# An audio tower on one core: queries by one product over 374 columns, with the normed input kept in a second order

## The chip, the cores and the metric

The kernel runs on 1 core of one Trainium2 chip. The metric is the device time of one execution in microseconds (us). Before the change it is 1549.77 us, the median of 3 runs (1549.43 to 1549.98).

## What is computed

64 sequences of 375 frames with 128 features each go through three stages. The first mixes and pools frames (374 of them are used, which gives 187 tokens a sequence), the second is attention with 8 heads whose queries are x Q_h with no key projection, the third is a shared feed-forward layer plus one expert of eight for each token.

```python
z0 = tanh(|core[0]| * X * X)
for i in range(4):
    X = tanh(X @ W_in[i] + b_in[i])
    z = |core[i + 1]| * X * X
    z_list.append(tanh(z @ W_out[i] + b_out[i]))
h = mean of the five, then the mean of each two frames
xn = layernorm(h)
scores = einsum('bnd,hde,bme->bhnm', xn, Q, xn)     # Q: 8 x 128 x 128
h = h + (softmax(scores) @ xn) @ V                  # V: 8 x 128 x 16
h = h + experts(layernorm(h)) + gelu(layernorm(h) @ sw1.T) @ sw2.T
```

## The kernel before

Two sequences form a pair, 374 token columns. There are 32 pairs, all in fp32. The attention part is a software pipeline written out by hand: iteration `it` (from -2 to 33, from 4 on as a loop of two iterations a turn) works on pair a = it + 2 (mixer), b = it + 1 (layer norm and queries), c = it (scores and softmax), d = it - 1 (weighted sums, second norm) and e = it - 2 (routing). Each iteration has 12 steps, n = 0 to 11, and every engine has its own list of what it does in which step (`step` in the block of that engine); the engines meet only through semaphores. After the loop come the shared layer and the 101 tiles of the experts.

The mixer of a pair is 16 units u = 0 to 15 (L1048): a product of 374 columns on TensorE into one bank, then a tanh on ScalarE (L643). Units of the inner kind are squared by GpSimd (L532) for the pairs from 2 on, and the outer units read the squares. Unit 8 stands at the head of step 6, unit 9 at its end, unit 10 in step 7 and unit 11 in step 8.

The normed input of pair b is transposed by TensorE at the end of step 5 (`normed_T`) and copied by ScalarE in step 6, behind the tanh of unit 8, into `xnT` (L670, semaphore `xnT_ok`). `xnT` holds the 374 tokens in order; sequence 0 is 128 main columns and 59 tails, sequence 1 is 59 tails and 128 main columns, so that the mains of both lie 246 columns apart (`mains_of`) and the two tails lie side by side (`tails_of`).

`queries` (L1088 to L1100) makes the queries of head j, with j = 0 at the end of step 6, then one a step (two in step 9), and j = 7 in step 0 of the next iteration. A head is two products: the mains, 256 columns (L1098), and the tails, 118 (L1099). Even heads lie main first, odd ones tail first. All go through one bank, `b_ps`, so each waits until VectorE has copied the one before out of it (`qx_copy`, L815, semaphore `qx_ok`). The pairs 0 and 31 (`alone`) transpose one step later and use a second bank for heads 1, 3 and 5.

VectorE's list around the change: at the end of step 5 `place_rows` (L849 to L861); at the head of step 6 the copy of transposed probabilities `pT` (L897), then the row maxima of scores 6 (`neg_max`, L902), then `qx_copy` of query 0. ScalarE's exponentials of step n (L678) wait for those maxima; in step 6 they stand between the copy of xnT and the tanh of unit 9. TensorE's scores of step n wait for the exponentials of step n - 2.

Every matrix product in fp32 shows as two matmul instructions in the trace, each with its own weight load.

Of the kernel before, what the change touches and what calls it, by code (L numbers as in the profile page):

```python
# [44 lines left out]
TOK = FRAMES // 2  # L45
PAIRS = BATCH // 2
HALF = TOK
COLS = 2 * HALF
RT = -(-COLS // 128)
PADDED = RT * 128  # L50
M1 = TOK - 128
TAILS = 2 * M1
MAIN2 = 128 + TAILS
# [32 lines left out]
def wait(eng, sem, count):  # L86

    if not (isinstance(count, int) and count <= 0):
        eng.wait_ge(sem, count)
# [56 lines left out]
def runs(pair):  # L146

    return not isinstance(pair, int) or 0 <= pair < PAIRS


def tower(nc, xT, w_in, b_in, w_out, b_out, core, q_w, v_w, gate_w, w1, w3, w2, sw1, sw2, out):
    ctx = ExitStack()
    with ctx:
        def sb(name, shape, dt=F32):
            return ctx.enter_context(nc.sbuf_tensor(name, shape, dt))
# [12 lines left out]
        q_sb = sb("q_sb", [128, HEADS, D])  # L168
# [29 lines left out]
        ve1 = sb("ve1", [128, RT])  # L198
        rstd1 = sb("rstd1", [128, RT])
        xn = sb("xn", [128, RT, D])  # L200
        xnT = [sb(f"xnT{i}", [128, 2 * MAIN2]) for i in range(2)]
        QX = HEADS * COLS
        qx = [wide[:, i * QX:i * QX + QX].rearrange("p (i b n) -> p i b n", i=HEADS // 2, b=2) for i in range(2)]
        xv = [sb(f"xv{i}", [128, 2, HEADS, VW]) for i in range(2)]
# [91 lines left out]
        def query_bank(b, j):  # L296

            if j not in (1, 3, 5) or not alone(b):
                return b_ps
            return pT1_ps if b == 0 else mix_ps  # L300

        def alone(b):

            return isinstance(b, int) and b in (0, PAIRS - 1)
# [21 lines left out]
        def tails_of(cols):  # L326

            return cols[:, 128:MAIN2]
# [5 lines left out]
        def mains_of(cols):  # L334

            return cols.rearrange("p (b n) -> p b n", b=2)[:, :, 0:128]

        def probs_T_bank(n):
# [9 lines left out]
            "filled", "dummy_rows",  # L348
            "gp_const", "dve_const", "core_ready",
            "xin_loaded", "x_squared", "mix_mm", "mix_act", "z0_act", "squared", "z_added", "pooled_ok",  # L350
            "hT_tr", "h_out", "stat1", "mean1", "var1_eps", "rstd1_ok", "xn_ok", "xn_tr", "xnT_ok",
            "qx_mm", "qx_ok", "xv_mm", "xv_ok", "h_kept",
            "score_mm", "max_ok", "exp_ok", "pT_tr", "pTA_ok", "pTB_ok", "pv_mm", "oT_ok", "oT_tr",
            "rden_ok", "attn_ok", "h2_ok", "stat2", "mean2", "var2_eps", "rstd2_ok", "xn2_ok",
# [388 lines left out]
        def _(dve):  # L743
# [59 lines left out]
            def pool(b, h):  # L803

                wait(dve, s["z_added"], b * 8 + 6 + h + 1)
                if h == 0:
# [2 lines left out]
                dve.tensor_tensor(pooled[:, h * HALF:h * HALF + TOK], pairs[:, :, 0], pairs[:, :, 1],  # L809
                                  ALU.add).then_inc(s["pooled_ok"], 1)  # L810

            def qx_copy(b, j, p):
                wait(dve, s["qx_mm"], b * 8 + j + 1)
                src = query_bank(b, j)[:, 0:COLS].rearrange("p (b n) -> p b n", b=2)
                dve.tensor_copy(qx[p][:, j // 2, :, HALF * (j % 2):HALF * (j % 2) + HALF], src).then_inc(s["qx_ok"], 1)  # L815
# [58 lines left out]
            def add_shared(k):  # L874

                y = ysh_ps[k % 2]
                dve.wait_ge(base_in[k % BASES], (k // BASES + 1) * 16)
                dve.wait_ge(s["ysh_mm"], k + 1)
                if k < DENSE - 1:
                    sums, part = base[k % BASES], y[:, 0:PADDED].rearrange("p (t n) -> p t n", t=RT)  # L880
                else:
                    sums, part = base[k % BASES][0:LAST, 0, :], y[0:LAST, 0:D]
                dve.tensor_tensor(sums, sums, part, ALU.add).then_inc(s["base_ok"], 1)

            def step(it, par):
                a, b, c, d, e = it + 2, it + 1, it, it - 1, it - 2
                for n in range(STEPS):
                    hp, m = divmod(n, 3)
                    q, two = (d, 3) if hp == 0 else (c, hp - 1)
                    if m == 0 and squared_by_dve(a):  # L890
                        square(a, hp, 0)
                        square(a, hp, 1)
                    if isinstance(it, int) and (it, n) in ADDED:
                        add_shared(ADDED.index((it, n)))
                    if m == 0 and runs(q):
                        wait(dve, s["pT_tr"], (q * 4 + two) * 3 + 1)
                        dve.tensor_copy(pT0[:, 2 * two:2 * two + 2, 0, :],  # L897
                                        probs_T_bank(3 * two)[:, 0:COLS].rearrange("p (h n) -> p h n", h=2))\
                           .then_inc(s["pTA_ok"], 1)
                    if runs(c):  # L900
                        wait(dve, s["score_mm"], c * STEPS + n + 1)
                        dve.tensor_reduce(neg_max[0:score_rows(n), n % 4, :], scores_in(c, n), AX.X, ALU.max, negate=True)\  # L902
                           .then_inc(s["max_ok"], 1)
                    if n == 1 and runs(e):
                        wait(dve, s["gate_mm"], e + 1)
                        dve.tensor_copy(logits[:, :, :], d_ps[:, 0:RT * E].rearrange("p (t e) -> p t e", t=RT))\
                           .then_inc(s["logits_ok"], 1)
                    if n == 0 and runs(c):
                        qx_copy(c, 7, par)
                    if n == 1 and runs(b):  # L910
                        pool(b, 0)
                        pool(b, 1)
                    if n == 1 and runs(c):
                        values_copy(c, par)
                    if n == 2 and runs(e):
                        choose(e)
                    if n == 3 and runs(b):
                        wait(dve, s["h_out"], b + 1)
                        layernorm([h_raw[:, t, :] for t in range(RT)], st1, mv1, "stat1", "mean1", b)
                    if n == 3 and runs(d):  # L920
                        merge(d, 0, 1 - par)
                    if n == 4 and runs(d):

                        wait(dve, s["pv_mm"], d * 2 + 2)
                        weighted_copy(1)
                    if n == 4 and runs(b):
                        wait(dve, s["rstd1_ok"], b + 1)
                        for t in range(RT):
                            dve.tensor_scalar(xn[:, t, :], h_raw[:, t, :], mv1[:, t, 0:1], rstd1[:, t:t + 1],
                                              ALU.subtract, ALU.mult).then_inc(s["xn_ok"], 1)  # L930
                    if n == 5 and runs(e):
                        place_rows(e, par)
                    if n >= 6 and runs(b):
                        qx_copy(b, n - 6 + (n > 9), 1 - par)
                    if n == 7 and runs(d):
                        merge(d, 1, 1 - par)
                    if n == 7 and runs(d):
                        wait(dve, s["h2_ok"], d * 2 + 2)
                        layernorm([h2[1 - par][:, t, :] for t in range(RT)], st2, mv2, "stat2", "mean2", d)
                    if n == 9 and runs(d):  # L940
                        wait(dve, s["rstd2_ok"], d + 1)
                        wait(dve, scattered[1 - par], (d - 1 + par) * (RT * 8))
                        for t in range(RT):
                            dve.tensor_scalar(rows[1 - par][:, t, 0:D], h2[1 - par][:, t, :], mv2[:, t, 0:1],
                                              rstd2[:, t:t + 1], ALU.subtract, ALU.mult).then_inc(s["xn2_ok"], 1)
                    if n == 9 and runs(b):
                        qx_copy(b, 4, 1 - par)
                    if n == 10 and runs(c):

                        wait(dve, s["pv_mm"], c * 2 + 1)  # L950
                        weighted_copy(0)
                    if n == 11 and runs(d):
                        wait(dve, s["xn2_tr"], d + 1)
                        wait(dve, s["xn2T_stored"], d * 16)
                        dve.tensor_copy(xn2T[:, :], d_ps[:, 0:PADDED]).then_inc(s["xn2T_ok"], 1)
# [4 lines left out]
            n = 0  # L960
# [84 lines left out]
        def _(pe):  # L1045
# [41 lines left out]
            def queries(b, j, p):  # L1087
                if j == 0:  # L1088
                    wait(pe, s["xnT_ok"], b + 1)
                    if isinstance(b, int) and b == 0:  # L1090
                        pe.wait_ge(s["attn_weights"], 48)
                else:
                    wait(pe, s["qx_ok"], b * 8 + j - (1 if alone(b) and j < 7 else 0))
                    if isinstance(b, int) and b == PAIRS - 1 and j == 1:
                        pe.wait_ge(s["mix_act"], PAIRS * 16)
                out = query_bank(b, j)[:, 0:COLS].rearrange("p (b n) -> p b n", b=2)
                tail, main = (128, 0) if j % 2 == 0 else (0, M1)
                pe.matmul(out[:, :, main:main + 128], q_sb[:, j, :], mains_of(xnT[p][:, :]), start=True, stop=True)  # L1098
                pe.matmul(out[:, :, tail:tail + M1], q_sb[:, j, :],  # L1099
                          tails_of(xnT[p]).rearrange("p (b n) -> p b n", b=2), start=True, stop=True)\  # L1100
                  .then_inc(s["qx_mm"], 1)

            def values(c, p):

# [272 lines left out]
```

## Time and profile before

| what | us |
|---|---|
| median of 3 runs | 1549.77 |
| the profiled execution | 1549.68 |
| its span | 1547.9 |
| PE busy | 1519.9 |
| PEld busy | 1280.6 |
| DVE busy | 1015.9 |
| ACT busy | 931.2 |
| POOL busy | 867.4 |

The span is that of the profiled execution from its first to its last instruction. PE is TensorE's matmul side and PEld its weight loads, DVE is VectorE, ACT is ScalarE, POOL is GpSimd. The granted clock of TensorE is 0.998 of full speed over the span.

### The profile page before, as it was taken

The page shows a single profiled execution, that of the slowest core. Times are in us where ns is not written, and L with a number is a line of the kernel's source. Part 1 is how long each engine was busy: PE and PEld are TensorE (multiplying, and loading weights), DVE is VectorE, ACT ScalarE, POOL GpSimd, SP SyncE. Part 2 cuts the span into 40 slices and gives each one's busy share as a digit, 9 for nine tenths or more (in the row PEclk, how much of TensorE's full clock was granted, in tenths as well). Part 3 has the DMA queues.
Part 4 walks back from the last instruction along what each step waited for, and adds up shares of the span by engine and source line. Part 5 has one row for each costly group of instructions (what it writes and reads, how often), then busy time and mean ns, then how long its engine had stood idle before and what let it go on. Part 6 is the DMA issues. An engine that isn't in the chain of part 4 may idle for free.

```text
span 1547.9 us, 39518 instructions
## 1 busy us (share of the span) xinstructions
PE 1519.9 (98%) x11309; PEld 1280.6 (83%) x11310; DVE 1015.9 (66%) x2935; ACT 931.2 (60%) x2131; POOL 867.4 (56%) x1079
## 2 busy tenths in 40 slices
PE   6999999999999999999999999999999999999997
PEld 2788888888888888888888888888787799999997
DVE  4567777677777777777677777678411147777775
ACT  4666666666666666666666666665433345555553
POOL 4555666665666665666665666662220026666665
PEclk9999999999999999999999999999999999999999
DMA  3001000011000011000011000001374423333332
GB/s 128 11 21 36 26 27 27 27 36 35 25 25 27 27 36 35 25 25 27 25 38 35 25 25 27 26 30 52 116 218 126 111 57 46 48 48 47 48 47 28
DMA packets 88128, 71.57 MB, mean 46 GB/s; under 512 B 10112, under 2 KB 79744, under 8 KB 87936
## 3 DMA queue, kind: packets, MB, share of 16 engines
q1 hardware_dynamic: 69616, 57.48, 12.9%
q0 software_dynamic: 17872, 13.01, 5.8%
q8 instruction: 35, 0.57, 0.2%
q10 hardware_dynamic: 576, 0.27, 0.1%
q14 instruction: 29, 0.24, 0.1%
HBM read 39.28 MB, written 32.10 MB: 46 GB/s over the span
## 4 chain that ended last, share of the span: by engine, by line
PE 96%; DVE 2%; ACT 1%; issue 0%; DMA 0%; POOL 0%; POOLq 0%; SPq 0%; ACTq 0%; DVEq 0%
PE side_ps L1066 16%; PE score_ps L1130 15%; PE side_ps L1098 7%; PE bank L1313 6%; PE score_ps L1313 6%; PE bank L1217 5%; PE bank L1150 5%; PE bank L1066 5%; PE side_ps L1099 3%; PE bank L1168 3%; PE bank L1325 3%; PE side_ps L1325 3%; PE score_ps L1201 3%; PE side_ps L1201 3%; PE bank L1172 3%; PE bank L1151 2%
## 5 line engine op out<-in xcount | busy, mean ns | idle before, releaser
L532 POOL TENSOR_TENSOR sq<-xl 128x374 f32<-128x374 f32 x240 | 194.4, 810 | 209.6 <-ACT xl L643 209.1
L1130 PE MATMUL score_ps<-xnT,wide 128*128 128x187 f32 x1512 | 305.2, 324 | 0.0
L902 DVE TENSOR_REDUCE neg_max<-score_ps 128x2 f32<-128x374 f32 x378 | 204.9, 542 | 133.0 <-PE score_ps L1130 123.9
L1130 PEld LDWEIGHTS score_ps<-xnT,wide 128*128 128x128 f32 x1512 | 244.3, 188 | 38.8 <-issue 0.6
L815 DVE COPY wide<-side_ps 128x374 f32<-128x374 f32 x253 | 138.2, 546 | 120.0 <-PE side_ps L1099 114.0
L643 ACT ACTIVATE xl<-side_ps,b_in_sb 128x374 f32<-128x374 f32 x248 | 142.0, 573 | 105.6 <-PE side_ps L1066 102.6
L580 POOL TENSOR_TENSOR z_sum<-z_sum,z 128x374 f32<-128x374 f32 x192 | 186.3, 994 | 12.9 <-ACT z L643 12.8
L678 ACT ACTIVATE wide<-score_ps,neg_max 128x187 f32<-128x187 f32 x378 | 136.5, 414 | 44.2 <-DVE neg_max L902 44.0
L615 POOL DMA_INDIRECT out_rows<-h_raw,tile_ids x76 | 118.9, 1564 | 78.4 <-DVE h_raw L1034 65.1
L1066 PE MATMUL side_ps<-xl,w_in_sb 128*128 128x374 f32 x372 | 155.0, 498 | 0.1
L1098 PE MATMUL side_ps<-xnT,q_sb 128*128 128x256 f32 x506 | 151.2, 380 | 0.6 <-ACT xnT L670 0.6
L678 ACT ACTIVATE prob<-score_ps,neg_max 128x187 f32<-128x187 f32 (+1 forms) x378 | 136.2, 414 | 22.4 <-DVE neg_max L902 22.3
L609 POOL CAST tile_ids<-z 128x1 int32<-128x1 f32 x101 | 77.1, 763 | 125.9 <-DMA z<-sorted_rows 101.2
L536 POOL DMA_INDIRECT sorted_rows<-rows,place_i x96 | 102.3, 1066 | 79.2 <-DVE place_i L861 44.7
L653 ACT ACTIVATE pT<-bank 128x374 f32<-128x374 f32 x128 | 62.2, 486 | 101.8 <-PE bank L1151 101.7
L1098 PEld LDWEIGHTS side_ps<-xnT,q_sb 128*128 128x128 f32 x506 | 89.0, 190 | 31.7 <-ACT xnT L670 0.8
L1066 PE MATMUL side_ps<-sq,w_out_c 128*128 128x374 f32 x256 | 105.7, 495 | 4.1 <-DVE sq L801 2.7
L1313 PE MATMUL bank<-xn,up_w 128*128 128x128 f32 x808 | 106.8, 275 | 0.0
L1099 PEld LDWEIGHTS side_ps<-xnT,q_sb 128*128 128x128 f32 x506 | 95.6, 189 | 13.5
L1313 PE MATMUL score_ps<-xn,up_w 128*128 128x128 f32 x808 | 106.7, 275 | 0.0
L643 ACT ACTIVATE z<-bank,b_out_sb 128x374 f32<-128x374 f32 x128 | 73.2, 572 | 55.4 <-PE bank L1066 55.2
L1066 PE MATMUL bank<-sq,w_out_c 128*128 128x374 f32 x256 | 102.2, 481 | 0.6 <-DVE sq L801 0.6
(179 smaller groups left out, 3392.6 us busy)
## 6 DMA issues: line engine op xcount, KB each, us to landing
xin<-in_xT SPq DMA_DIRECT2D x31, 374.0 KB, 3.1
z<-sorted_rows SPq DMA_DIRECT2D x101, 66.0 KB, 1.8
xn2T_store<-xn2T SPq DMA_DIRECT2D x32, 187.0 KB, 2.9
sq<-xn2T_store SPq DMA_DIRECT2D x31, 192.0 KB, 2.5
h_store<-rows SPq DMA_DIRECT2D x32, 128.0 KB
wide<-in_w SPq DMA_DIRECT2D x16, 256.0 KB, 3.8
w_sb<-in_w SPq DMA_DIRECT2D x1, 2048.0 KB, 9.4
h_store<-rows SPq DMA_DIRECT2D x32, 59.0 KB
```

The source lines that it names most:

```text
L532: gp.tensor_tensor(sq[i][:, h, :], xl[i][:, h, :], xl[i][:, h, :], ALU.mult).then_inc(s["squared"], 1)
L580: gp.tensor_tensor(z_sum[:, h, :], left[:, h, :], right[:, h, :], ALU.add)\
L615: gp.indirect_dma_start(out, bass.IndirectOffsetOnAxis(ap=tile_ids[n % RES][:, :], axis=0), res[n % RES][:, :], None, bounds_check=ROWS - ...
L643: act.activation(dst[:, h, :], mix_bank(a, u)[:, 0:FRAMES], ACT.Tanh, bias=bias[:, i:i + 1])\
L678: e = act.activation(prob[hp % 2][0:score_rows(n), row, half * HALF:half * HALF + TOK], scores_in(c, n)[:, t, :], ACT.Exp, bias=neg_max[0: ...
L815: dve.tensor_copy(qx[p][:, j // 2, :, HALF * (j % 2):HALF * (j % 2) + HALF], src).then_inc(s["qx_ok"], 1)
L902: dve.tensor_reduce(neg_max[0:score_rows(n), n % 4, :], scores_in(c, n), AX.X, ALU.max, negate=True)\
L1066: pe.matmul(mix_bank(a, u)[:, 0:FRAMES], w[:, i, :], rhs[:, h, :], start=True, stop=True)\
L1098: pe.matmul(out[:, :, main:main + 128], q_sb[:, j, :], mains_of(xnT[p][:, :]), start=True, stop=True)
L1099: pe.matmul(out[:, :, tail:tail + M1], q_sb[:, j, :], tails_of(xnT[p]).rearrange("p (b n) -> p b n", b=2), start=True, stop=True)\
L1130: v = pe.matmul(out[:, t, :], q, xnT[p][:, half * HALF:half * HALF + TOK], start=True, stop=True)
L1313: m = pe.matmul(up_ps[2 * i + n % 2][:, c * 128:c * 128 + 128], up_w[n % SLOTS][:, i, c * 128:c * 128 + 128], xgT[n % 2][:, :], start=True ...
```

## The change

The buffer of xnT grows from 492 to 748 columns and `xnT` becomes a window that starts at its column 187. A new function of VectorE makes three copies inside it: the tails and the mains of sequence 0 ahead of the window, and the tails of sequence 1 behind its mains. With them both orders, main first and tail first, can be read as two stretches of 187 columns. The function stands at the head of step 6 (for pairs 0 and 31 later in step 6) and waits for `xnT_ok`. Heads 1 to 7 become one product of 374 columns each, behind a second wait for `xnT_twice`. Head 0 stays as two products.

```diff
-        xnT = [sb(f"xnT{i}", [128, 2 * MAIN2]) for i in range(2)]
+        xnT_all = [sb(f"xnT{i}", [128, 2 * COLS]) for i in range(2)]
+        xnT = [x[:, TOK:TOK + 2 * MAIN2] for x in xnT_all]
...
+            def turned_copies(b, p):
+
+                wait(dve, s["xnT_ok"], b + 1)
+                x = xnT[p]
+                dve.tensor_copy(xnT_all[p][:, 0:M1], x[:, 128:TOK])
+                dve.tensor_copy(xnT_all[p][:, M1:TOK], x[:, 0:128])
+                dve.tensor_copy(x[:, COLS:COLS + M1], x[:, TOK:MAIN2]).then_inc(s["xnT_twice"], 1)
+
...
+                    if n == 6 and runs(b) and not alone(b):
+                        turned_copies(b, 1 - par)
                     if m == 0 and runs(q):
                         wait(dve, s["pT_tr"], (q * 4 + two) * 3 + 1)
...
+                    if n == 6 and alone(b):
+                        turned_copies(b, 1 - par)
                     if n >= 6 and runs(b):
                         qx_copy(b, n - 6 + (n > 9), 1 - par)
...
-                out = query_bank(b, j)[:, 0:COLS].rearrange("p (b n) -> p b n", b=2)
-                tail, main = (128, 0) if j % 2 == 0 else (0, M1)
-                pe.matmul(out[:, :, main:main + 128], q_sb[:, j, :], mains_of(xnT[p][:, :]), start=True, stop=True)
-                pe.matmul(out[:, :, tail:tail + M1], q_sb[:, j, :],
-                          tails_of(xnT[p]).rearrange("p (b n) -> p b n", b=2), start=True, stop=True)\
-                  .then_inc(s["qx_mm"], 1)
+                if j == 0:
+                    out = query_bank(b, j)[:, 0:COLS].rearrange("p (b n) -> p b n", b=2)
+                    pe.matmul(out[:, :, 0:128], q_sb[:, j, :], mains_of(xnT[p][:, :]), start=True, stop=True)
+                    pe.matmul(out[:, :, 128:TOK], q_sb[:, j, :],
+                              tails_of(xnT[p]).rearrange("p (b n) -> p b n", b=2), start=True, stop=True)\
+                      .then_inc(s["qx_mm"], 1)
+                    return
+                wait(pe, s["xnT_twice"], b + 1)
+                tokens = (xnT[p].rearrange("p (b n) -> p b n", b=2) if j % 2 == 0 else
+                          xnT_all[p][:, :].rearrange("p (b n) -> p b n", b=2))[:, :, 0:TOK]
+                pe.matmul(query_bank(b, j)[:, 0:COLS].rearrange("p (b n) -> p b n", b=2), q_sb[:, j, :], tokens,
+                          start=True, stop=True).then_inc(s["qx_mm"], 1)
```

## Rows read from the trace of the kernel before

**Rows 1.** The page, the chain that ended last, its shares by engine.
```profile
PE 96%; DVE 2%; ACT 1%; issue 0%; DMA 0%; POOL 0%; POOLq 0%; SPq 0%; ACTq 0%; DVEq 0%
```

**Rows 2.** Table by window: busy us of each engine (instructions), clock, DMA share, GB/s.
```profile
100.00:900.00 800.00, 800.00 (x5868) 653.07 (x5870) 586.26 (x1830) 538.38 (x1279) 517.06 (x650) 1.00 0.10 29
```

**Rows 3.** Timeline of TensorE, steps 6 and 7: start us, us, engine, line, operation, tiles.
```profile
623.97 0.80 PE L1066 MATMUL side_ps<-xl,w_in_sb 128*128 128x374 f32 x2
624.61 0.80 PE L1130 MATMUL score_ps<-xnT,wide 128*128 128x187 f32 x4
...
625.57 0.79 PE L1066 MATMUL side_ps<-xl,w_in_sb 128*128 128x374 f32 x2
626.20 0.59 PE L1098 MATMUL side_ps<-xnT,q_sb 128*128 128x256 f32 x2
626.64 0.38 PE L1099 MATMUL side_ps<-xnT,q_sb 128*128 128x118 f32 x2
626.85 0.80 PE L1130 MATMUL score_ps<-xnT,wide 128*118 128x187 f32 x4
...
627.81 0.60 PE L1098 MATMUL side_ps<-xnT,q_sb 128*128 128x256 f32 x2
...
628.46 0.80 PE L1066 MATMUL side_ps<-sq,w_out_c 128*128 128x374 f32 x2
```

**Rows 4.** Timeline of ScalarE, step 6; in brackets the idle time before.
```profile
624.81 0.57 ACT L643 ACTIVATE xl<-side_ps,b_in_sb 128x374 f32<-128x374 f32 x1
625.28 0.47 ACT L670 ACTIVATE xnT<-side_ps 128x374 f32<-128x374 f32 x1
626.03 0.73 ACT L678 ACTIVATE wide<-score_ps,neg_max 128x187 f32<-128x187 f32 x2 [0.27 <-DVE neg_max L902]
626.64 0.57 ACT L643 ACTIVATE xl<-side_ps,b_in_sb 128x374 f32<-128x374 f32 x1
```

**Rows 5.** Timeline of VectorE, steps 5 and 6.
```profile
622.90 0.55 DVE L902 TENSOR_REDUCE neg_max<-score_ps 128x2 f32<-128x374 f32 x1 [0.27 <-PE score_ps L1130]
623.36 0.17 DVE L849 TENSOR_TENSOR place<-bank,next_place 128x24 f32<-128x24 f32 x1
...
625.45 0.55 DVE L902 TENSOR_REDUCE neg_max<-score_ps 128x2 f32<-128x374 f32 x1 [0.68 <-PE score_ps L1130]
627.05 0.55 DVE L815 COPY wide<-side_ps 128x374 f32<-128x374 f32 x1 [1.06 <-PE side_ps L1099]
```

**Rows 6.** Timeline of GpSimd, step 6.
```profile
625.46 0.81 POOL L532 TENSOR_TENSOR sq<-xl 128x374 f32<-128x374 f32 x1 [0.31 <-ACT xl L643]
```

**Rows 7.** Timeline one iteration earlier; then lines by themselves: ns min/median/max, starts.
```profile
590.99 0.98 DVE L861 TENSOR_TENSOR place_i<-place_f,pad_far 128x3 int32<-128x3 f32 x1
591.89 0.53 DVE L897 COPY pT<-bank 128x374 f32<-128x374 f32 x1
...
590.97 0.98 POOL L580 TENSOR_TENSOR z_sum<-z 128x374 f32<-128x374 f32 x1 [0.37 <-ACT z L643]
...
L861 DVE TENSOR_TENSOR place_i<-place_f,pad_far x32: 160/163/982, 126.1 to 1117.4; 128x3 int32<-128x3 f32 x32
...
L944 DVE TENSOR_SCALAR rows<-rows,mv,rstd x96: 330/382/1017, 103.0 to 1103.8; 128x128 f32<-128x128 f32 x96
...
L1012 DVE COPY up_w<-wide x101: 426/427/529, 1255.7 to 1531.9; 128x512 f32 x101
```

**Rows 8.** Lines by form (busy us, mean ns), and VectorE's timeline in steps 3 and 4.
```profile
L778 DVE BATCH_NORM_AGGREGATE mv<-st 128x2 f32<-128x6 f32 x192 | 20.0, 160 | 5.5
...
619.15 0.31 DVE L778 BATCH_NORM_AGGREGATE mv<-st 128x2 f32<-128x6 f32 x3
...
621.77 0.85 DVE L929 TENSOR_SCALAR xn<-h_raw,mv,rstd 128x128 f32<-128x128 f32 x3
```

**Rows 9.** Timeline near the start, where a query waits for VectorE's copy.
```profile
43.45 0.54 DVE L815 COPY wide<-bank 128x374 f32<-128x374 f32 x1
...
44.05 0.70 PE L1098 MATMUL bank<-xnT,q_sb 128*128 128x256 f32 x2 [1.06 <-DVE wide L815]
```

More of the change, by code:

```diff
@@ L350, in tower @@
             "xin_loaded", "x_squared", "mix_mm", "mix_act", "z0_act", "squared", "z_added", "pooled_ok",
-            "hT_tr", "h_out", "stat1", "mean1", "var1_eps", "rstd1_ok", "xn_ok", "xn_tr", "xnT_ok",
+            "hT_tr", "h_out", "stat1", "mean1", "var1_eps", "rstd1_ok", "xn_ok", "xn_tr", "xnT_ok", "xnT_twice",
             "qx_mm", "qx_ok", "xv_mm", "xv_ok", "h_kept",
```

## The prediction

> **What bounds the kernel now.** I read the chain of waits first: TensorE carries 96% of it, no other engine more than 2% [rows 1]. The table by window says the same of the attention stage: from 100 to 900 us TensorE is busy for all of the 800 us at full granted clock (1.00), VectorE for 73% [rows 2]. So anything that TensorE does not issue there is saved, and any wait it meets is paid in full; VectorE, ScalarE and GpSimd cost nothing as long as they deliver before TensorE arrives. Then I read the timeline of one iteration engine by engine around step 6 [rows 3 to 6], because that is where the change puts its new work. The pattern repeats with each pair: the iterations with an ordinary pair b (1 to 30) are it = 0 to 29, so 30 of them.
>
> In step 6 TensorE starts mixer unit 8 at 623.97, the scores at 624.61, unit 9, query 0 at 626.20, step 7's scores at 626.85, two transposes, query 1 at 627.81 and mixer unit 10 at 628.46, with no gap [rows 3]. ScalarE answers unit 8 with a tanh at 624.81, copies xnT at 625.28 (to 625.75), then does exp 6 at 626.03 and the tanh of unit 9 at 626.64 [rows 4]. VectorE reduces scores 6 at 625.45, then copies query 0 at 627.05 to 627.60, 0.21 us before TensorE takes query 1 into the same bank [rows 3, 5]. GpSimd squares the tanh of unit 8 from 625.46 for 0.81 us, to 626.27 [rows 6]. These few tenths of a microsecond are what the new copies have to fit into.
>
> **What goes.** Each query of heads 1 to 7 now takes a product of 256 columns and one of 118; it becomes one of 374. The columns stay the same. From the first to what follows the second it is 626.20 to 626.85 and 627.81 to 628.46, 0.65 us; a product of 374 columns takes 623.97 to 624.61, 0.64 us [rows 3]. So 0.01 us a query; with starts shown to 0.01 us, the bounds are 0 and 0.02. Seven queries are 0.07 us an iteration, for 30 iterations 2.1 us, and the first and the last pair's 14 queries 0.1 us more. Halving the instruction count buys little, because the weight load of the short product is already laid beside the stream.
>
> The Trainium skill, "TensorE: Matmul & The Clock Gate", section "Back-to-back issue gap", puts a fixed 2.5 ns on each warm matmul beyond its columns. In the trace a query is four matmul instructions and would be two, so by that page 5 ns a query, an estimate of 1.1 us in all in place of my 2.2. The rows above bracket it.
>
> **What comes, on VectorE.** Three copies, SBUF to SBUF, of 59, 128 and 59 columns at the very head of step 6, behind a wait for the xnT copy of ScalarE. Behind them in VectorE's queue stand pT's copy, the reduce of scores 6 and the copy of query 0. Two prices.
>
> First the copies. The trace has no such copy of this size. A copy of 512 columns SBUF to SBUF takes 427 ns [rows 7] and a tiny one, which only aggregates a few values, 160 ns [rows 8]; the line between gives about 0.19 us for 59 columns and 0.23 for 128. Instructions overlap their neighbours: three of 160 ns span 0.31 us, so they start 0.075 us apart, 0.085 less than they last. That makes spacings of 0.105, 0.14 and 0.105 us, 0.35 in all. Bounds: 0.075 each (the 160 ns operation, 0.23 in all) and 0.26 each (three scalings of 128 columns span 0.85 us and the fastest of this size takes 0.33; 0.78 in all) [rows 7, 8].
>
> Second the place. They may start at 625.75 + 0.03 = 625.78, in the middle of GpSimd's square (625.46 to 626.27). The trace shows what happens to a VectorE instruction that meets one: place_i, an addition of three values, starts at 590.99 beside a GpSimd addition of 590.97 to 591.95 and takes 0.98 us, though the fastest of its kind takes 160 ns [rows 7]. It ends 0.02 after GpSimd, and the next instruction is recorded 0.06 before GpSimd's end. Not only two-input operations suffer: the one-input scaling of L944 takes from 330 up to 1017 ns [rows 7]. So I hold the first copy until 626.27.
>
> The Trainium skill says the same of copies, which the rows do not show: "SBUF — State Buffer", section "SBUF: two separate sides", tells that VectorE in a two-port mode and GpSimd take a shared port pair exclusively, one waiting for the whole instruction of the other. "VectorE: DVE Perf Modes", section "What auto-detection actually checks", lets fp32 copies of equal odd length run in such a mode. By it the three copies would be held.
>
> **The sum of the chain.** Copy 1 ends about 0.03 later than a tiny one, so copy 2 starts at 626.24, copy 3 at 626.38, pT's copy at 626.49. From a reduce to what follows is 0.46 us (622.90 to 623.36) and I take this for pT's copy too: reduce 6 at 626.95, ending 627.50 (0.55), the copy of query 0 at 627.41, ending 627.96 [rows 5]. TensorE, when it really waits for such a copy, is recorded 0.06 after its end (43.45 + 0.54 = 43.99 to 44.05), and the first matmul lasts about 0.11 longer, since its weights were not loaded ahead: 0.70 for the pair against 0.59 [rows 3, 9]. Query 1 therefore counts from 628.13 instead of 627.81: a stall of 0.32 us.
>
> It has a second part. Exp 6 waits for reduce 6: 627.53 instead of 626.03. The tanh of unit 9 stands 0.61 behind it: 628.14, ending 628.71 (0.57) [rows 4]. Mixer unit 10 on TensorE waits for that tanh. It would come at 628.13 + 0.65 = 628.78; released only at 628.71 + 0.05 = 628.76, too late to load its weights ahead (0.11, as above), it counts from 628.87: another 0.09 us. After that everything stands about 0.4 us later together, and the next products wait for nothing new: tails of the transposes need pT's copy, done at 627.0, and the scores of step 8 (629.42 before) need exp 6, done by 628.3. GpSimd squares unit 9 at 628.8, 1.5 us later, but TensorE needs it only for unit 11, 1.6 us behind unit 10. TensorE has no idle time in the window that could take the delay back [rows 2].
>
> Per iteration 0.41 - 0.07 = 0.34 us, times 30 = 10.1 us. The first and last pair have an order of their own, with the copies after scores and a second bank for the queries; there I count -0.1 for the products and nothing for the copies (at most one wait of about 0.8 us each, the square). The profiled execution took 1549.68 us (span 1547.9, so 1.8 around it), 0.09 below the median of 1549.77. 1549.7 + 10.0 = 1559.7; I say **1559.6 us**, 0.6% slower. The second wait of each query, for xnT_twice, costs nothing: the scores at 624.61 follow two waits and stand 0.64 behind the product ahead like others [rows 3].
>
> **Ends of this case.** With copies at 0.075 us apiece the chain is 0.12 us shorter: 30 x 0.12 = 3.6 us, 1556.0. If only the first stall is met (0.32 - 0.07 = 0.25): 1557.2. With copies at 0.26 us it is 0.78 - 0.35 = 0.43 longer: 30 x 0.43 = 12.9, 1572.5. Own range 1555 to 1564.
>
> **Rivals.**
> 1. *Copies are not held by GpSimd* (not slower). They run at 625.78; copy 2 at 625.89, copy 3 at 626.03, pT's copy 626.13, reduce 6 at 626.59, copy of query 0 at 627.05, exactly where it stands now, ending 627.60. TensorE would be served at 627.77, before 627.81. The tanh of unit 9 would end at 628.35, which leaves unit 10 at 628.46 to 628.51. So 0 to 0.05 us of stall against 0.07 gained: 1549.7 - 2.2 + 0 to 1.5 = 1547.5 to 1549.0, say 1548.2. It decides from the point where the three copies are done by about 626.2. For it: no copy SBUF to SBUF in the trace is seen held (the 512-column one reaches 529 ns at most, though beside short GpSimd work). Against it: one- and two-input operations both are.
> 2. *The stall is twice as long*, because each copy costs what a small scaling does, or because the exposed weight load is met at both places and at a third: up to 1572.5. Against it: the 512-column copy is quick for its size.
> 3. *Part of it is absorbed*: VectorE gets in earlier than GpSimd's end, and the stall is 0.1 to 0.2 us: 1549.7 + 30 x (0.03 to 0.13) = 1550.6 to 1553.6.
>
> **Chances.** Forecast 0.63 (1555 to 1564), rival 2 0.12 (1564 to 1573), rival 3 0.10 (1550 to 1555, three quarters of it slower than can be told from no change), rival 1 0.15 (1546 to 1550, a third of it faster than can be told). No change means within 0.2%, 3.1 us, about what this measurement can tell. Slower 0.63 + 0.12 + 0.07 = 0.82, taken as 0.80; within 0.15; faster 0.05. The range 1549 to 1567 leaves out most of rival 1 and the far part of rival 2.
>
> **What would show it.** In the profile after: the first copy of the three about 0.5 us long and ending with a GpSimd square, the other two 0.23 and 0.19 (right), or all at 0.2 beside a running square (rival 1). Idle time of TensorE "until VectorE's query copy" of about 0.2 us ahead of query 1 in 30 iterations, and something ahead of mixer unit 10 for "ScalarE xl". An iteration of 33.5 instead of 33.2 us. The query products 0.64 apart. A time below 1553 would show the chain wrong, one above 1567 a dearer copy or a third stall.

## The result

The changed kernel takes 1562.34 us (median of 4 runs, 1560.73 to 1563.70); before it is 1549.60 beside it. The ratio is 1.0082, with a 95% interval of 1.0064 to 1.0099: 12.7 us slower. The forecast was 1559.6 us. The profiled execution took 1562.58 us, its span 1559.7. One execution further below (1591.16 us, mean granted clock 0.947, with the tanh of unit 9 first) fell in a second, slower state of the chip and is left out of the ratios.

The table by window of the changed kernel, same columns and stretch as [rows 2]:

```profile
100.00:900.00 800.00, 800.00 (x5474) 602.05 (x5474) 598.83 (x1888) 529.81 (x1267) 510.78 (x641) 1.00 0.10 29
```

TensorE is still busy all the time by this table, with 394 matmul instructions fewer in it. A wait of some tenths of a microsecond hides in such a figure, because the modelled ends of matmuls bridge it. What shows it is the length of an iteration. ScalarE's copy of xnT comes once in each; these are the copies for pairs 2 and 30 in the timeline of ScalarE, before the change:

```profile
94.08 0.48 ACT L670 ACTIVATE xnT<-side_ps 128x374 f32<-128x374 f32 x1
...
1023.68 0.47 ACT L670 ACTIVATE xnT<-side_ps 128x374 f32<-128x374 f32 x1
```

and after it:

```profile
96.63 0.48 ACT L671 ACTIVATE xnT<-side_ps 128x374 f32<-128x374 f32 x1
...
1035.29 0.47 ACT L671 ACTIVATE xnT<-side_ps 128x374 f32<-128x374 f32 x1
```

The 28 iterations between take 929.60 us before and 938.66 after: 33.20 and 33.524 us each, 0.324 more. For the 30 ordinary pairs that is 9.7 of the 12.7 us. When these iterations begin 2.5 us (96.63 against 94.08) are already lost; 0.3 of them belong to pair 1, and the rest comes from pair 0 (last experiment).

Now step 6 of one iteration. Timeline of VectorE in the changed kernel, to be held against [rows 5]:

```profile
599.98 0.53 DVE L817 COPY xnT<-xnT 128x59 f32<-128x59 f32 x1 [0.62 <-ACT xnT L671]
600.42 0.21 DVE L818 COPY xnT<-xnT 128x128 f32<-128x128 f32 x1
600.56 0.18 DVE L819 COPY xnT<-xnT 128x59 f32<-128x59 f32 x1
600.66 0.53 DVE L908 COPY pT<-bank 128x374 f32<-128x374 f32 x1
601.12 0.53 DVE L913 TENSOR_REDUCE neg_max<-score_ps 128x2 f32<-128x374 f32 x1
601.57 0.53 DVE L824 COPY wide<-side_ps 128x374 f32<-128x374 f32 x1
```

Timeline of GpSimd, answering [rows 6]:

```profile
599.65 0.81 POOL L533 TENSOR_TENSOR sq<-xl 128x374 f32<-128x374 f32 x1 [0.31 <-ACT xl L644]
```

The first copy, 59 columns, starts 0.33 us into GpSimd's square and takes 0.53 us; it ends at 600.51, 0.05 after the square. The third is as long in columns and takes 0.18. So it is in most of the 32 pairs: the first takes 0.528 us in the median and 0.184 at the least, the third 0.179 in the median. Everything that stood behind the copies is late by what they waited: the copy of query 0 ends at 602.10.

Timeline of TensorE, answering [rows 3]:

```profile
601.68 0.38 PE L1169 MATMUL bank<-ident,prob 128*128 128x128 f32 x2
601.89 0.27 PE L1170 MATMUL bank<-ident,prob 118*128 118x118 f32 x1
602.16 0.90 PE L1119 MATMUL side_ps<-xnT,q_sb 128*128 128x374 f32 x2
603.00 0.89 PE L1079 MATMUL side_ps<-sq,w_out_c 128*128 128x374 f32 x2
603.72 0.38 PE L1169 MATMUL bank<-ident,prob 128*118 128x128 f32 x2
```

Timeline of ScalarE, answering [rows 4]:

```profile
601.68 0.73 ACT L679 ACTIVATE wide<-score_ps,neg_max 128x187 f32<-128x187 f32 x2 [1.74 <-DVE neg_max L913]
602.29 0.57 ACT L644 ACTIVATE xl<-side_ps,b_in_sb 128x374 f32<-128x374 f32 x1
```

Query 1 (L1119) starts 0.27 us behind the last transpose, where it was 0.11 before the change, and 0.06 behind the end of the copy it waited for. Mixer unit 10 follows after 0.84 us and what follows that after 0.72, each where a product of 374 columns needs 0.63. Those are 0.16 + 0.21 + 0.09 = 0.46 us in one iteration.

### The profile page after: what moved, and what is told of

Read it like the earlier page. It is cut to its first block, busy times and chain, and to the rows that moved or that the text cites. A ratio compares the mean times of both kernels' runs of the same rounds, so it can differ in the third digit from the quotient of the medians.

```text
span 1559.7 us, 38940 instructions
## 1 busy us (share of the span) xinstructions
PE 1531.2 (98%) x10861; PEld 1221.3 (78%) x10862; DVE 1039.3 (67%) x3031; ACT 927.3 (59%) x2131; POOL 867.0 (56%) x1079
## 4 chain that ended last, share of the span: by engine, by line
PE 96%; DVE 2%; ACT 1%; issue 0%; DMA 0%; POOL 0%; POOLq 0%; SPq 0%; ACTq 0%; DVEq 0%
PE side_ps L1079 16%; PE score_ps L1149 15%; PE side_ps L1119 9%; PE bank L1332 6%; PE score_ps L1332 6%; PE bank L1236 5%; PE bank L1079 5%; PE bank L1169 5%; PE bank L1187 3%; PE bank L1344 3%; PE side_ps L1344 3%; PE score_ps L1220 3%; PE side_ps L1220 3%; PE bank L1191 3%; PE bank L1170 2%; PE bank L1084 2%
## 5 line engine op out<-in xcount | busy, mean ns | idle before, releaser
L1119 PE MATMUL side_ps<-xnT,q_sb 128*128 128x374 f32 x442 | 178.3, 484 | 0.0
L1119 PEld LDWEIGHTS side_ps<-xnT,q_sb 128*128 128x128 f32 x442 | 76.6, 189 | 30.7 <-DVE wide L824 6.9
L1332 PEld LDWEIGHTS bank<-xn,up_w 128*128 128x128 f32 x808 | 98.3, 192 | 0.2 <-issue 0.2
```

The costliest lines, as they stand in the source:

```text
L1119: pe.matmul(query_bank(b, j)[:, 0:COLS].rearrange("p (b n) -> p b n", b=2), q_sb[:, j, :], tokens, start=True, stop=True).then_inc(s["qx_m ...
L1332: m = pe.matmul(up_ps[2 * i + n % 2][:, c * 128:c * 128 + 128], up_w[n % SLOTS][:, i, c * 128:c * 128 + 128], xgT[n % 2][:, :], start=True ...
```

## The experiments

Each was compared with the kernel before on its own chip. There the medians of before were 1550.84 us for the first four and 1550.41 for the second four, so ratios compare better than times. The iteration is always taken as above, from the copies of xnT for pairs 2 and 30.

| run | median us | ratio to before | interval | iteration us |
|---|---|---|---|---|
| one product, no copies | 1547.05 | 0.9974 | 0.9964 to 0.9984 | 33.063 |
| copies, two products | 1566.03 | 1.0091 | 1.0074 to 1.0107 | 33.651 |
| copies as reductions | 1554.36 | 1.0023 | 1.0014 to 1.0033 | 33.292 |
| pair 0 as before | 1559.84 | 1.0055 | 1.0039 to 1.0072 | 33.522 |
| late copies | 1548.17 | 0.9981 | 0.9973 to 0.9990 | 33.063 |
| late copies, pair 0 as before | 1545.33 | 0.9970 | 0.9959 to 0.9981 | 33.063 |
| tanh of unit 9 first | 1555.45 | 1.0029 | 1.0017 to 1.0040 | 33.318 |
| the changed kernel again | 1561.66 | 1.0070 | 1.0056 to 1.0085 | 33.522 |

### The product alone

```diff
-                    if n == 6 and runs(b) and not alone(b):
-                        turned_copies(b, 1 - par)
...
-                    if n == 6 and alone(b):
-                        turned_copies(b, 1 - par)
...
-                wait(pe, s["xnT_twice"], b + 1)
...
+            for x in xnT_all:
+                dve.memset(x[:, 0:TOK], 0.0)
+                dve.memset(x[:, TOK + COLS:2 * COLS], 0.0)
```

> One product for heads 1 to 7, but no copies on VectorE and no wait for them: the second order of the normed input is left at zero, so the queries of those columns are wrong (this part of the computation is left out). It prices the product alone. Theory (the whole loss of the change is the chain behind the copies in step 6, the product itself saves the rest): in the changed kernel query 1 and mixer unit 10 stand about 0.455 us late together while an iteration grew only by 0.32, so a query saves (0.455 - 0.32) / 7 = 0.019 us; the iteration here is 33.20 - 0.135 = 33.07 us and the time 1549.6 - 32 x 0.135 = 1545.3 us. Rival (a query saves 0.01 us, as the prediction took from two rows): 1547.4 us and 33.13 us. Rival (the single product over a strided input is itself slower, and the copies cost nothing): 33.5 us and about 1560 us.

Measured: 33.063 us an iteration, 0.137 less than before, so 0.0196 us a query; the time is 0.26% lower, with single runs from 1545.43 to 1549.89. The iteration meets the theory's 33.07 us, against 33.13 and 33.5 of the rivals. The median of 1547.05 us by itself would lie nearer to the first rival's 1547.4 than to the theory's 1545.3, but the kernel before is 1.2 us slower on this chip too, and the beginning scatters (last experiment); the iteration decides. The single product is worth almost twice what two rows read to 0.01 us had suggested. The run left out both the copies and the wait for them; the run with late copies, which has both, has the same 33.063 us.

### The copies alone

```diff
-                tokens = (xnT[p].rearrange("p (b n) -> p b n", b=2) if j % 2 == 0 else
-                          xnT_all[p][:, :].rearrange("p (b n) -> p b n", b=2))[:, :, 0:TOK]
-                pe.matmul(query_bank(b, j)[:, 0:COLS].rearrange("p (b n) -> p b n", b=2), q_sb[:, j, :], tokens,
-                          start=True, stop=True).then_inc(s["qx_mm"], 1)
+                out = query_bank(b, j)[:, 0:COLS].rearrange("p (b n) -> p b n", b=2)
+                tail, main = (128, 0) if j % 2 == 0 else (0, M1)
+                pe.matmul(out[:, :, main:main + 128], q_sb[:, j, :], mains_of(xnT[p][:, :]), start=True, stop=True)
+                pe.matmul(out[:, :, tail:tail + M1], q_sb[:, j, :],
+                          tails_of(xnT[p]).rearrange("p (b n) -> p b n", b=2), start=True, stop=True)\
+                  .then_inc(s["qx_mm"], 1)
```

> The three copies at the head of step 6 and the wait of TensorE for them as in the changed kernel, but each query as two products as before: the reverse of the run without copies. Theory (copies cost 0.455 us an iteration, the product gives 0.135 back): 1562.3 + 32 x 0.135 = 1566.6 us, an iteration of 33.66 us. Rival (the product is what costs): back at about 1550 us, 33.2 us.

Measured: 33.651 us, 0.451 more than before; the rival, 33.2 us, falls. So the two parts of the change add up: + 0.451 for the copies where they stand, - 0.137 for the product, + 0.314 together against + 0.324 measured.

### Is it the place or the hold by GpSimd?

```diff
-                dve.tensor_copy(xnT_all[p][:, 0:M1], x[:, 128:TOK])
-                dve.tensor_copy(xnT_all[p][:, M1:TOK], x[:, 0:128])
-                dve.tensor_copy(x[:, COLS:COLS + M1], x[:, TOK:MAIN2]).then_inc(s["xnT_twice"], 1)
+                def one(v):
+                    return v.rearrange("p (n o) -> p n o", o=1)
+                dve.tensor_reduce(xnT_all[p][:, 0:M1], one(x[:, 128:TOK]), AX.X, ALU.add)
+                dve.tensor_reduce(xnT_all[p][:, M1:TOK], one(x[:, 0:128]), AX.X, ALU.add)
+                dve.tensor_reduce(x[:, COLS:COLS + M1], one(x[:, TOK:MAIN2]), AX.X, ALU.add).then_inc(s["xnT_twice"], 1)
```

> As the changed kernel, but each of the three copies is written as a row reduction over one element, which moves the same columns. It tells a hold by GpSimd from a place that is simply late. Theory (a plain copy takes both ports and is held until GpSimd's square ends, a reduction isn't): the first starts about 0.03 us after xnT is there and takes 0.2 us and not 0.53 beside a running square; the three space 0.14, 0.21 and 0.14, so pT's copy starts 0.2 us earlier than with held copies, the iteration is 33.52 - 0.20 = 33.32 us and the time 1562.3 - 30 x 0.20 = 1556.3 us. Rival (the first instruction after a wait for ScalarE is slow whatever it is, or the reductions are held too): the first still takes 0.5 us, and with the slower two behind it the time is 1563 to 1566 us.

The timeline of VectorE and, first, GpSimd's square in this kernel:

```profile
597.98 0.81 POOL L533 TENSOR_TENSOR sq<-xl 128x374 f32<-128x374 f32 x1 [0.31 <-ACT xl L644]
...
598.31 0.22 DVE L819 TENSOR_REDUCE xnT<-xnT 128x59 f32<-128x59 f32 x1 [0.62 <-ACT xnT L671]
598.44 0.28 DVE L820 TENSOR_REDUCE xnT<-xnT 128x128 f32<-128x128 f32 x1
598.64 0.20 DVE L821 TENSOR_REDUCE xnT<-xnT 128x59 f32<-128x59 f32 x1
598.76 0.54 DVE L910 COPY pT<-bank 128x374 f32<-128x374 f32 x1
```

Behind the same wait and again 0.33 us into the square, the first takes 0.22 us and not 0.53 (at most 0.217 in any of the 32 pairs), the square lasts 0.81 us as before, and pT's copy starts 0.45 us after the first of the three where it was 0.68. The iteration is 33.292 us, 0.23 shorter than in the changed kernel. So a plain copy is held by GpSimd's square and a reduction is not, though it is the slower operation: 0.28 against 0.21 us for 128 columns. The place costs too: with nothing held the iteration is still 0.23 us over the one without copies. That is not the whole share of the hold, since the reductions are slower. The chain up to pT's copy is 0.68 us long in the changed kernel and costs 0.46 us over the iteration without copies; it is 0.45 long here and costs 0.23. Copies that nobody holds would start 0.10, 0.14 and 0.10 us apart, 0.34 in all. By the same slope, an estimate, they would cost 0.12 us at this place, and the hold is 0.34 of the 0.46.

The Trainium skill, "SBUF — State Buffer", section "SBUF: two separate sides", says that VectorE in a two-port mode and GpSimd exclude each other for a whole instruction. By that rule copies should be held and a one-port reduction not, and the runs agree (0.53 and 0.22 us).

### The second part of the stall

```diff
+                    if n == 6 and runs(a):
+                        mixer_tanh(a, 9)
...
-                    if runs(a) and m != 2:
+                    if runs(a) and m != 2 and n != 6:
                         mixer_tanh(a, 4 * hp + 1 + m)
```

The first two lines stand right behind ScalarE's copy of xnT, ahead of the exponentials.

> As the changed kernel, with one thing moved on ScalarE in step 6: the tanh of mixer unit 9 stands ahead of the exponentials of step 6, so it no longer waits behind the reduce that the copies hold back. Theory (the loss has two parts, 0.265 us at query 1 and 0.19 us at mixer unit 10, the second through this tanh alone): an iteration of 33.52 - 0.19 = 33.33 us, 30 x 0.19 = 5.7 us less than the changed kernel, about 1556.6 us. Rival (all of it is the late copy of query 0, and unit 10 only follows): 33.52 us and no difference.

Measured: 33.318 us, 0.204 less than the changed kernel. TensorE's timeline in it:

```profile
599.48 0.90 PE L1121 MATMUL side_ps<-xnT,q_sb 128*128 128x374 f32 x2
600.21 0.79 PE L1081 MATMUL side_ps<-sq,w_out_c 128*128 128x374 f32 x2
600.84 0.38 PE L1171 MATMUL bank<-ident,prob 128*118 128x128 f32 x2
```

Query 1 is late as before (0.73 to what follows), unit 10 no longer (0.63). The second part runs through this tanh alone, as the theory had it, and the rival falls.

### The same copies a little later

```diff
-                    if n == 6 and runs(b) and not alone(b):
-                        turned_copies(b, 1 - par)
...
-                    if n == 6 and alone(b):
+                    if n == 6 and runs(b):
                         turned_copies(b, 1 - par)
```

> As the changed kernel, but the three copies stand in step 6 behind pT's copy and the reduce of scores 6, right ahead of the copy of query 0, for all pairs. Theory (only the place costs: at the head they hold the reduce and query 0's copy back): reduce 6 ends as before the change, the first copy starts in GpSimd's square and is still held to its end (about 0.4 us), all three are done 0.3 us before query 0's copy can start, TensorE meets no wait, and what is left is the saving of the run without copies, 0.137 us a pair: an iteration of 33.06 us and 4.4 us less than before the change, plus up to 2 us once in pair 0, where query 1 still waits for the copies: a ratio to before of 0.997 to 0.9985. Rival (the copies cost wherever they stand, because VectorE or GpSimd is then late elsewhere): an iteration over 33.2 us and a time above before.

Measured: 33.063 us, to the last digit the iteration without copies. In the version with pair 0 as before, which has the same step 6, the timeline of VectorE is:

```profile
589.90 0.53 DVE L911 TENSOR_REDUCE neg_max<-score_ps 128x2 f32<-128x374 f32 x1
590.36 0.32 DVE L817 COPY xnT<-xnT 128x59 f32<-128x59 f32 x1
590.60 0.21 DVE L818 COPY xnT<-xnT 128x128 f32<-128x128 f32 x1
590.73 0.18 DVE L819 COPY xnT<-xnT 128x59 f32<-128x59 f32 x1
591.41 0.55 DVE L824 COPY wide<-side_ps 128x374 f32<-128x374 f32 x1 [0.50 <-PE side_ps L1111]
```

and TensorE's:

```profile
592.17 0.80 PE L1118 MATMUL side_ps<-xnT,q_sb 128*128 128x374 f32 x2
592.81 0.79 PE L1077 MATMUL side_ps<-sq,w_out_c 128*128 128x374 f32 x2
593.43 0.38 PE L1168 MATMUL bank<-ident,prob 128*118 128x128 f32 x2
```

The first copy is still held (0.407 us in the median of the pairs), but the reduce is already through and VectorE idles 0.50 us behind the copies. Query 1 and unit 10 take 0.64 and 0.62. The rival falls: it costs nothing there. The copies are not done later than in the changed kernel, either: in both, the third ends 1.27 us after ScalarE's copy of xnT starts, since the square of GpSimd sets the end of the first. What changed is that pT's copy and the reduce no longer stand behind them.

### Pair 0

```diff
-                if j == 0:
+                if j == 0 or isinstance(b, int) and b == 0:
...
-                wait(pe, s["xnT_twice"], b + 1)
+                wait(pe, s["xnT_twice"], b + 0)
```

with no copies for b = 0 and every head of pair 0 in its old order of two products, on the changed kernel and on the one with late copies.

> As the changed kernel, but pair 0 keeps two products for each head and has no copies. In the changed kernel the transposed input of pair 1 is copied 2.2 us later than before, where the one of pair 0 was 0.6 us earlier, so about 2.8 us were lost once, between 37 and 47 us: query 1 of pair 0 waits for the copies, the granted clock shows 0.50 from 38 to 41 us, and VectorE's squares then stand beside GpSimd's sums. Theory (all this comes from that wait): 1562.3 - 2.8 = 1559.5 us, the clock at 1.00 there. Rival (the beginning differs for another reason, such as code loading): 1562 us with the clock still low.

> As the run with late copies, and pair 0 keeps its two products a head, with no copies and no wait. Theory: an iteration of 33.06 us, nothing lost in pair 0, 31 x 0.137 = 4.2 us less than before: about 1545.4 us against 1549.6, ratio 0.997, and below the late copies by up to 2 us. Rival (what differed at the beginning comes by chance, from TensorE's clock there): no difference to the late copies beyond the scatter.

> The changed kernel once more, beside the others on their chip. Theory: an iteration of 33.52 us again; the time scatters by 2 to 3 us with TensorE's clock between 36 and 48 us, where some executions show 0.50 and others 1.00, also without the copies. Rival: the low clock is there in each execution of this kernel and in none of the one before.

Measured: on the changed kernel the iteration stays at 33.522 us and the 2.5 us that were lost before pair 2 shrink to 0.5 (its xnT copy is at 94.62, against 96.63 and 94.08). The loss lies between the xnT copies of pairs 0 and 1. Before the change:

```profile
36.41 0.48 ACT L670 ACTIVATE xnT<-side_ps 128x374 f32<-128x374 f32 x1 [2.76 <-PE side_ps L1071]
...
62.07 0.48 ACT L670 ACTIVATE xnT<-side_ps 128x374 f32<-128x374 f32 x1
```

The changed kernel:

```profile
35.85 0.48 ACT L671 ACTIVATE xnT<-side_ps 128x374 f32<-128x374 f32 x1 [2.77 <-PE side_ps L1084]
...
64.29 0.48 ACT L671 ACTIVATE xnT<-side_ps 128x374 f32<-128x374 f32 x1
```

That is 25.66 and 28.44 us, 2.8 us more. It is 25.67 in both versions with pair 0 as before, 27.42 in the changed kernel taken again, and 28.3 to 28.9 in the five others, the product alone among them (28.63).

With late copies, keeping pair 0 as before makes 2.8 us in the median, 1545.33 against 1548.17 on the same chip; six of its seven executions lie below the lowest of the eleven with late copies. This is the lowest median of all, 0.30% below the kernel before and 1.0% below the changed one (1561.66 on that chip), though the intervals of the three versions below 1550 us overlap.

What is lost in pair 0 shows in the table by window, columns as in [rows 2], the clock being the third figure from the end. Before the change:

```profile
37.00:41.00 4.00, 4.00 (x19) 3.09 (x20) 2.14 (x4) 2.17 (x5) 1.16 (x2) 1.00 0.00 0
```

The changed kernel:

```profile
37.00:41.00 4.00, 3.53 (x8) 1.96 (x7) 1.71 (x6) 0.33 (x1) 0.00 (x0) 0.57 0.00 0
```

The changed kernel with pair 0 as before:

```profile
37.00:41.00 4.00, 3.85 (x18) 3.05 (x19) 1.94 (x4) 2.16 (x6) 0.95 (x2) 1.00 0.00 0
```

The product alone, with no copies and no wait for them:

```profile
37.00:41.00 4.00, 3.35 (x9) 2.30 (x10) 1.58 (x4) 0.94 (x2) 0.00 (x0) 0.54 0.00 0
```

In the pipeline's first iterations TensorE waits for others again and again, and just there the granted clock fell to about half, the level of 1.2 GHz: for 3.4 us in the changed kernel (37.5 to 41.0) and for almost 7 us with the product alone. In the window above 8 or 9 matmuls went where 19 had gone. My expectation put it on the wait for the copies. The last row contradicts that: no copies, no wait, and the clock is down all the same. It was down in all six profiled executions in which pair 0 had one product a head (0.54 to 0.91 in this window), and also in the one with copies and two products (0.63); it stood at 1.00 in the three that left pair 0 wholly as it was.

The single product of pair 0 is not what brings it down, either. With the product alone, these are a stretch of the table by window and the first changed product on TensorE:

```profile
37.50:38.00 0.50, 0.34 (x2) 0.00 (x0) 0.00 (x0) 0.13 (x1) 0.00 (x0) 0.50 0.00 0
...
39.83 1.47 PE L1117 MATMUL bank<-xnT,q_sb 128*128 128x374 f32 x2
```

The clock is down 2 us before TensorE reaches anything that was changed. The same holds for the copies with two products (down from about 38.1, query 1 at 39.9) and for the changed kernel taken again (from about 36.9, query 1 at 37.8).

The other executions say how often. Each has its mean granted clock on record, and the scatter goes with it: on the chip of the experiments the kernel before took 1549.41 to 1550.07 us where the mean was 0.998 and 1551.16 to 1554.25 where it was 0.995 or 0.996 (at 0.997 it was 1549.36 to 1552.64); the product alone took 1545.43 to 1546.45 at 0.998 and 1546.91 to 1549.89 at 0.995 or 0.996. A mean of 0.998 was reached in 21 of 61 executions of the kernels without copies in pair 0 (4 of 10 with the product alone) and in none of 40 with them. So the low clock comes in some executions of the kernel before as well, and more often in the kernels with copies for pair 0, with one product a head or with two. What in pair 0 does that, and what decides between two executions of one kernel, stays open. The changed kernel taken again fits this: its clock was down in the profile, and its four executions lie within 0.23 us (1561.57 to 1561.80), where the expectation had 2 to 3 us of scatter.

## Why the prediction was right, and where it was off

The sign, the place, the two stalls and their causes came as forecast, and the measured time lies in the range and in the case's own range of 1555 to 1564. Term by term:

- *The product.* Forecast 0.07 us an iteration, measured 0.137. The bounds of 0 to 0.02 us a query held, with the truth at the upper one. The failed step is reading a difference of 0.01 us from rows that are rounded to 0.01; the run of the product alone gives 0.0196. The estimate from the Trainium skill, "TensorE: Matmul & The Clock Gate", section "Back-to-back issue gap", 5 ns a query, was further off; the runs show four times that. The page gives it for a matmul by itself.
- *The length of the copies.* Forecast 0.19, 0.23 and 0.19 us free of GpSimd, measured 0.18 at the least for the first, 0.215 and 0.18. From 59 to 128 columns is 0.036 us, 0.52 ns a column, the slope that the 512-column copy had given.
- *The hold.* Forecast to GpSimd's end plus 0.05, measured 0.05. Rival 1, no hold, is refuted for copies by the run with reductions.
- *The stall at query 1.* Forecast 0.32, measured 0.16 in start and 0.11 in the exposed weight load, 0.27. The copy of query 0 ended 0.05 earlier than the sum had it: it starts 0.03 earlier, and it takes 0.53 us and not 0.55.
- *The stall at unit 10.* Forecast 0.09, measured 0.19. Half of the difference mirrors the shorter stall ahead of it. The other half is the hand-over from ScalarE, taken as 0.05 us from query 0 of pair 0 (36.89 to 36.94). Here the tanh ends at 602.86 and unit 10 starts at 603.00; in the run with reductions it is 600.97 to 601.10. It is 0.13 or 0.14 us in all 24 iterations of the loop (pairs 5 to 28), and 0.05 or 0.06 in the written-out ones of pairs 2, 3, 4 and 29. In the loop's iterations the profile puts TensorE's idle time there down to "issue" and not to ScalarE. The iterations outside the loop are as long (33.51 to 33.52 us), as the tanh ends later there against query 1.
- *Per iteration.* Forecast 0.41 - 0.07 = 0.34, measured 0.46 - 0.14 = 0.32. Two misses of opposite sign, so that the two sums agree so closely is luck; 30 x 0.324 = 9.7 us against the forecast's 10.1 (30 x 0.34 would be 10.2).
- *The first pair.* Forecast nothing beyond one wait of 0.8 us, measured 2.8 us in the profiled execution and 1.8 in the second one. The step that failed is to price the beginning by its waits alone, with the clock taken as 1.00 from the rows before. The 12.9 us between the two profiled executions are 9.7 for the 30 pairs, 2.8 for pair 0, less 0.6 since the first xnT copy came earlier (35.85 against 36.41) and less 0.1 at the end, and 1.1 outside the span (1562.58 - 1559.7 = 2.9 us, before 1549.68 - 1547.9 = 1.8). The last term was in no sum, and no run explains it.
- *The second wait of each query* cost nothing, as said: with it (late copies) and without it (the product alone) the iteration is 33.063 us.

Rival 2, a stall twice as long, and rival 3, a stall half absorbed, are both out by the length of the iteration.

## What to carry to other kernels

Where one engine is full and the others are not, new work on another engine is free only at certain points of its list: ask what is queued behind it and when the full engine comes for that. The same three copies cost 0.45 us an iteration ahead of a copy and a reduce and nothing behind them, though they are done at the same time in both orders. And look which GpSimd instruction runs at that moment: a plain copy inside SBUF waited for its end here, and if it can't be moved, a form that isn't held can be cheaper though it is slower (0.23 us less an iteration).

## What was not expected of the hardware

- A copy of 128 columns within SBUF takes 0.21 us and the same as a reduction over one element 0.28, but beside a running GpSimd square 59 columns take 0.53 and 0.22.
- One fp32 product over 374 columns instead of 256 + 118 saves 0.0196 us.
- TensorE starts 0.13 to 0.14 us after the end of the tanh it needs in the iterations of the loop, and 0.05 to 0.06 us after it in the same step of the written-out iterations; the cause is not tested. A matmul whose weights were not loaded ahead because of a wait takes about 0.1 us more in addition.
- The granted clock can fall to half in the first iterations of this kernel, where TensorE has gaps, for 3.4 to 7 us, and take 2 to 4 us with it, in some executions and not in others, also in those of the kernel before by their times and mean clocks.
